# New step order and load order without products of zeros, and the routing-weight product on GpSimd, in an eight-core hybrid layer

**Trace summary.** The page is one execution under the profiler, slowest core; times in us unless marked ns, Lnnn a source line. Parts: engine busy times, 40 slices in busy tenths (PEclk is TensorE's granted clock), DMA queues, the critical chain, the costliest instruction groups (busy, mean ns, idle before and its releaser), DMA issues.

```text
span 715.7 us, 17492 instructions; the slowest of 8 cores (702.0 to 715.7 us)
## 1 busy us (share of the span) xinstructions
PE 625.7 (87%) x7604; PEld 382.2 (53%) x7614; DVE 453.2 (63%) x918; ACT 201.0 (28%) x349; POOL 201.4 (28%) x163
## 2 busy tenths in 40 slices
PE   6899898998999999978699988756668899989996
PEld 2386355665566565645455555444334556546564
DVE  3453887878686787766469943458894258863333
ACT  1232524233533323334023321100212122323332
POOL 1013586914612410003313231320113013312322
PEclk9765767776877999989789997755689999999999
DMA  8500004000012013220522120020014011021210
GB/s 247 190 1 0 1 1 132 2 2 0 1 35 58 16 31 69 35 88 2 108 81 69 44 62 3 4 39 28 0 61 105 33 34 47 30 78 61 70 60 30
DMA packets 35551, 35.03 MB, mean 49 GB/s; under 512 B 19601, under 2 KB 25554, under 8 KB 34962
## 3 DMA queue, kind: packets, MB, share of 16 engines
q1 hardware_dynamic: 35474, 33.91, 17.4%
HBM read 30.62 MB, written 3.28 MB: 47 GB/s over the span
## 4 chain that ended last, share of the span: by engine, by line
PE 34%; DVE 12%; issue 6%; ACT 2%; POOL 1%; DMA 1%; SPq 0%; POOLq 0%; DVEq 0%; ACTq 0%
PE bank L366 15%; PE bank L403 7%; PE bank L1532 3%; PE bank L1555 2%; DVE fb_h L582 1%; PE bank L1603 1%; PE bank L359 1%; DVE fb_th L573 1%; DVE k_raw L1802 1%; PE bank L1591 1%; POOL fb_hp L486 1%; PE bank L1543 1%; DVE inverses L1777 1%; PE bank L1577 1%; PE bank L1620 1%
## 5 line engine op out<-in xcount | busy, mean ns | idle before, releaser
L486 POOL TENSOR_TENSOR fb_hp<-fb_h,fb_hp 128x512 f16<-128x512 f32 x54 | 65.2, 1208 | 212.3 <-ACT fb_hp L475 212.3
L403 PE MATMUL bank<-WD,fb_hp 128*128 128x256 f16 x648 | 84.6, 282 | 5.3 <-POOL fb_hp L486 5.3
L403 PEld LDWEIGHTS bank<-WD,fb_hp 128*128 128x128 f16 x648 | 63.7, 101 | 27.5 <-POOL fb_hp L486 10.1
L573 DVE TENSOR_TENSOR fb_th<-fb_th,fb_spread 128x512 f32<-128x512 f32 x48 | 33.9, 706 | 56.3 <-ACT fb_th L467 54.1
L366 PE MATMUL bank<-fb_xt,WU 128*128 128x512 f16 x216 | 58.9, 409 | 5.6 <-DVE fb_h L582 5.6
L475 ACT CAST fb_hp<-fb_h 128x512 f16<-128x512 f32 x54 | 33.4, 618 | 95.6 <-DVE fb_h L582 94.9
L366 PE MATMUL bank<-fb_xt,WG 128*128 128x512 f16 x216 | 58.8, 404 | 0.0
L284 POOL TENSOR_TENSOR ve<-ve,consts 128x1 f32<-128x1 f32 (+1 forms) x20 | 17.9, 894 | 138.5 <-DVE ve L279 138.5
L467 ACT ACTIVATE fb_th<-bank,FS 128x512 f32<-128x512 f32 x54 | 37.1, 686 | 67.4 <-PE bank L366 67.3
L582 DVE SCALAR_TENSOR_TENSOR fb_h<-bank,FU,fb_th 128x512 f32<-128x512 f32 x54 | 40.5, 750 | 15.2 <-PE bank L366 9.1
L366 PEld LDWEIGHTS bank<-fb_xt,WU 128*128 128x128 f16 x216 | 21.3, 104 | 34.1 <-DVE fb_h L582 8.0
(11 more groups left out here) (311 smaller groups left out, 1184.6 us busy)
## 6 DMA issues: line engine op xcount, KB each, us to landing
fb_spread<-fb_weights SPq DMA_DIRECT2D x48, 256.0 KB, 3.2
up<-fa_weights SPq DMA_DIRECT2D x12, 256.0 KB, 4.2
gate_down<-in_gate SPq DMA_DIRECT2D x1, 2304.0 KB, 15.7
up<-in_up SPq DMA_DIRECT2D x1, 2304.0 KB, 21.5
gate_down<-in_down SPq DMA_DIRECT2D x1, 2304.0 KB, 11.8
X<-in_x SPq DMA_DIRECT2D x2, 512.0 KB, 13.4
WR<-in_w_rkvo SPq DMA_DIRECT2D x1, 1024.0 KB, 6.4
gate_down<-fa_weights SPq DMA_DIRECT2D x4, 256.0 KB, 3.8
```

What stands on the lines that cost most here:

```text
L403: last = pe.matmul((YA, YB)[t // 2][:, (t % 2) * C:(t % 2) * C + C], self.hp[:, e % 2, ph, t * P:t * P + P], WD[:, pw, e, :], start=e == 0 ...
L486: eng.tensor_tensor(self.hp[:, e % 2, 1, :], self.h[:, :], self.hp[:, e % 2, 0, :], ALU.subtract)\
L573: dve.tensor_tensor(th, th, self.spread[r % SLOTS], ALU.mult).then_inc(self.s["wd"], 1)
```

**Old kernel.**

- time, median of 3 runs: 718.95 us (716.02 to 725.27)
- profiled execution: 717.51 us, span of its slowest core 715.7 us
- busy, slowest core: TensorE 625.7 us, VectorE 453.2, GpSimd 201.4, ScalarE 201.0
- chain that ended last: TensorE 34%, VectorE 12%, issue 6%
- granted TensorE clock, all cores: 0.839 to 0.884
- the same by stretch, slowest core: 20 to 40 us 0.69; 40 to 60 us 0.59; 80 to 200 us 0.73; 250 to 300 us 1.00; 460 to 500 us 0.52; 640 to 680 us 1.00

**Task.**

```python
# x: (16, 512, 256). Layer: x += attn_a(norm(x)); x += moe(norm(x)); x += attn_b(norm(x)); x += moe(norm(x))
def _route(x2d, router_weight, e_bias):          # per token: 4 of 16 experts, from 2 of 4 groups
    scores = sigmoid(x2d @ router_weight.T)
    ...
    tw = take_along_axis(scores, tidx, axis=1)
    return tidx, tw / (sum(tw, -1) + 1e-20) * 2.5
def _moe_forward(...):
    g = einsum('th,eih->tei', x, gate_w)         # every expert is computed for every token
    u = einsum('th,eih->tei', x, up_w)
    yo = einsum('tei,ehi->teh', silu(g) * u, down_w)
    routed = einsum('te,teh->th', combine, yo)   # combine: (tokens, 16), zero where not chosen
    return routed + shared                       # shared: 2 more experts, without a weight
def attn_a(x, ...):   # RWKV: mixes of x and its shift (w, k, v, r), a decay, chunks of 64 with a 16x16 state a head
    ...
def attn_b(x, ...):   # delta rule: chunks of 32 here, a triangular system per chunk and head, a 32x32 state a head
    ...
```

**Modification.** Both lists of steps are new: among others the squares and norms of the expert weights and the statistics of row 1 stand earlier in stage 1, and in stage 2 the second expert run opens among the last inversions and no longer inside the cross steps. All 55 products of zeros are gone. Row 1 of x is loaded before the gate and up weights, the layer-norm vectors after them. VectorE's `dve_up` no longer multiplies with the routing weight; GpSimd's new `pool_weigh` does, in place, at the same item. The wait for v at the first `intra` is new. The diff, with the middle of the lists left out:

```diff
--- before.py
+++ after.py
@@ -33,64 +33,64 @@
 SCHEDULE_1 = """
-    norm_x.0 decay_weights mix_in.0*16 mix_first.0*13 mix.0.0 squares.0 use.0.0*7 mix.0.1 norms_sum.0 norm_x.1
-    squares.1 use.0.1 decay_rates.0 mix.0.2 norms_sum.1 rates_first.0 use.0.2 norms_root norms_turn norms_max
-    factors scale.0.0 decays.0 mix.0.3 scale.0.1 high.0.0 high.0.1 scale.1.0 use.0.3*7 mix_in.1 prep.0
-    spread_first.0 decayed_first.0 products.0 scale.1.1 args.0.0 low.0.0.0 low.0.0.1 mix_first.1 scores.0.0
-    spread_next.0.0 mix.1.0 intra.0.0*1 low.0.1.0 inter.0.0 norm_y.0.0 args.0.1 low.0.1.1 scores.0.1 turn_y.0.0
...
-    ffn_turn.0 route.0*7 +1 spread_first.1 rank_groups.0 +3 scores.1.0 +2 decayed_first.1 products.1
-    rank_experts.0 +2 weigh.0 intra.1.0 +2 spread_next.1.0 +2 parts.0 inter.1.0 norm_y.1.0 args.1.1 +3
...
+    norm_x.0 squares.0 norm_x.1 decay_weights mix_in.0 norms_sum.0 squares.1 mix_first.0 mix.0.0 mix.0.1
+    norms_sum.1 norms_root use.0.0 mix.0.2 use.0.1 norms_turn norms_max factors decay_rates.0 mix.0.3
+    rates_first.0 use.0.2 scale.0.0 use.0.3 scale.0.1 scale.1.0 mix_in.1 decays.0 prep.0 spread_first.0
+    decayed_first.0 products.0 args.0.0 scores.0.0 intra.0.0 spread_next.0.0 inter.0.0 high.0.0 mix_first.1
+    low.0.0.0 mix.1.0 args.0.1 norm_y.0.0 mix.1.1 turn_y.0.0 scores.0.1 high.0.1 spread_next.0.1 scale.1.1
...
+    scores.1.1 ffn_turn.0 route.0 +1 rank_groups.0 +1 spread_next.1.1 rank_experts.0 weigh.0 turn_y.1.0 +2
+    args.1.2 project_y.1.0 +2 scores.1.2 parts.0 +4 intra.1.1 spread_next.1.2 inter.1.1 norm_y.1.1 norm_x1.1.0
...
 SCHEDULE_2 = """
...
-    outputs.0.15 invert.1.13.0 finish.0.2.3 invert.1.13.1 finish.0.1.4 invert.1.14.0 finish.0.2.4 invert.1.14.1
-    turn_out.0.3 finish.0.3.0 invert.1.15.0 finish.0.3.1 finish.0.3.2 invert.1.15.1 finish.0.3.3 cross.1.0.0
-    project.1.1 finish.0.3.4 cross.1.0.1 cross.1.1.0 cross.1.1.1 cross.1.2.0 ffn_turn.1 route.1 cross.1.2.1 +2
-    cross.1.3.0 +1 cross.1.3.1 rank_groups.1 cross.1.4.0 +1 rank_experts.1 weigh.1 cross.1.4.1 +2 cross.1.5.0 +1
-    cross.1.5.1 cross.1.6.0 +3 parts.1 +1 cross.1.6.1 cross.1.7.0 +1 cross.1.7.1 +5 values_turn.1.0 +11
...
+    invert.1.11.1 finish.0.2.4 finish.0.3.0 finish.0.3.1 finish.0.3.2 finish.0.3.3 finish.0.3.4 project.1.1
+    invert.1.12.0 invert.1.12.1 invert.1.13.0 invert.1.13.1 invert.1.14.0 invert.1.14.1 invert.1.15.0 ffn_turn.1
+    route.1 invert.1.15.1 rank_groups.1 cross.1.0.0 +2 rank_experts.1 weigh.1 +3 cross.1.0.1 parts.1 +2
+    values_turn.1.0 cross.1.1.0 cross.1.1.1 cross.1.2.0 +2 cross.1.2.1 +3 cross.1.3.0 cross.1.3.1 cross.1.4.0 +1
...
@@ -492,9 +492,14 @@
 
             def on_gpsimd(self, pool):
                 return {"g": lambda k, e, a: self.lo_step(pool, True, k, e - 1) if e > 0 and a == 0 else None,
+                        "u": lambda k, e, a: self.pool_weigh(pool, k, e) if a == 0 and e >= NS else None,
                         "d": lambda k, e, part: self.lo_step(pool, True, k, e) if (e, part) == (NE - 1, 0) else None}
 
-
+            def pool_weigh(self, pool, k, e):
+                r = e - NS
+                self.wait(pool, self.gated, k, e + 1)
+                self.wait(pool, f"spread{r % SLOTS}", k, 16 * (r // SLOTS + 1))
+                pool.tensor_tensor(self.th[:, :], self.th[:, :], self.spread[r % SLOTS], ALU.mult).then_inc(self.s["wd"], 1)
 
             def dve_turn(self, dve, k):
 
@@ -565,12 +570,6 @@
 
                 th = self.th[:, :]
                 if a < NH - 1:
-                    if e >= NS:
-                        r = e - NS
-                        self.wait(dve, self.gated, k, e + 1)
-
-                        self.wait(dve, f"spread{r % SLOTS}", k, 16 * (r // SLOTS + 1))
-                        dve.tensor_tensor(th, th, self.spread[r % SLOTS], ALU.mult).then_inc(self.s["wd"], 1)
                     return
                 if e < NS:
                     self.wait(dve, self.gated, k, e + 1)
@@ -712,13 +711,12 @@
                                      (DW1[:, :, :], decay_w1.rearrange("(a p) n -> p a n", p=P)),
                                      (DW2, decay_w2), (TD, time_decay.unsqueeze(0)), (UC[:, :], u_col)):
                         sp.dma_start(dst, src).then_inc(ld_mix, 16)
-                    for dst, src in ((WR[:, :, :, :], w_rkvo.rearrange("f (a p) n -> p f a n", p=P)),
-                                     (LNA[:, :, :], ln_a.rearrange("p (f a) -> p f a", a=NH)),
-                                     (CC16[:, :], c16)):
-                        sp.dma_start(dst, src).then_inc(ld_proj, 16)
+                    sp.dma_start(WR[:, :, :, :], w_rkvo.rearrange("f (a p) n -> p f a n", p=P)).then_inc(ld_proj, 16)
+                    sp.dma_start(X[1][:, :, :], x_rows[1]).then_inc(x_in[1], 16)
+                    sp.dma_start(CC16[:, :], c16).then_inc(ld_proj, 16)
                     sp.dma_start(G32, gate.rearrange("(a p) n -> p a n", p=P)).then_inc(w_in[0], 16)
                     sp.dma_start(U32v, up.rearrange("(a p) n -> p a n", p=P)).then_inc(w_in[1], 16)
-                    sp.dma_start(X[1][:, :, :], x_rows[1]).then_inc(x_in[1], 16)
+                    sp.dma_start(LNA[:, :, :], ln_a.rearrange("p (f a) -> p f a", a=NH)).then_inc(ld_proj, 16)
                     sp.dma_start(WRT[:, :, :], router.rearrange("(a p) n -> p a n", p=P)).then_inc(ld_route, 16)
                     sp.dma_start(EB[:, :], e_bias.unsqueeze(0).to_broadcast([P, E])).then_inc(ld_route, 16)
 
@@ -1204,6 +1202,8 @@
                             dve.sem_inc(late.empty(("score", row, i, n)), 1)
 
                     def intra(row, i):
+                        if i == 0:
+                            dve.wait_ge(R[row]["v"], 2)
                         b = late.wait_fill(dve, ("diag", row, i))
                         link(dve.tensor_tensor(DV[:, :], b[:, 0:C], VV[row][:, i, :], ALU.mult))
                         dve.sem_inc(late.empty(("diag", row, i)), 1)
```

More of the change, by code:

```diff
@@ L41 @@
[L41 to L45, removed]
@@ L46 @@
-    rates_first.1 turn_y.0.3 project_y.0.3 down_parts.0 norm_x1.0.3 down_parts.1 use.1.3 prep.1 args.1.0
-    ffn_turn.0 route.0*7 +1 spread_first.1 rank_groups.0 +3 scores.1.0 +2 decayed_first.1 products.1
-    rank_experts.0 +2 weigh.0 intra.1.0 +2 spread_next.1.0 +2 parts.0 inter.1.0 norm_y.1.0 args.1.1 +3
-    scores.1.1 turn_y.1.0 +6 spread_next.1.1 project_y.1.0 intra.1.1 norm_x1.1.0 +1 inter.1.1 norm_y.1.1 +2
-    args.1.2 +1 scores.1.2 turn_y.1.1 +2 project_y.1.1 intra.1.2 norm_x1.1.1 +1 spread_next.1.2 inter.1.2
@@ L51 @@
-    norm_y.1.2 args.1.3 +3 scores.1.3 turn_y.1.2 +2 project_y.1.2 intra.1.3 norm_x1.1.2 inter.1.3 +2 norm_y.1.3
-    +4 turn_y.1.3 +2 project_y.1.3 +35 norm_x1.1.3 +32 ffn_out.0
+    norm_x.0 squares.0 norm_x.1 decay_weights mix_in.0 norms_sum.0 squares.1 mix_first.0 mix.0.0 mix.0.1
+    norms_sum.1 norms_root use.0.0 mix.0.2 use.0.1 norms_turn norms_max factors decay_rates.0 mix.0.3
+    rates_first.0 use.0.2 scale.0.0 use.0.3 scale.0.1 scale.1.0 mix_in.1 decays.0 prep.0 spread_first.0
+    decayed_first.0 products.0 args.0.0 scores.0.0 intra.0.0 spread_next.0.0 inter.0.0 high.0.0 mix_first.1
@@ new lines @@
+    low.0.0.0 mix.1.0 args.0.1 norm_y.0.0 mix.1.1 turn_y.0.0 scores.0.1 high.0.1 spread_next.0.1 scale.1.1
+    high.1.0 low.0.0.1 use.1.0 project_y.0.0 intra.0.1 inter.0.1 args.0.2 norm_y.0.1 turn_y.0.1 low.0.1.0
+    low.0.1.1 norm_x1.0.0 scores.0.2 high.1.1 project_y.0.1 intra.0.2 inter.0.2 decay_rates.1 mix.1.2
+    spread_next.0.2 norm_y.0.2 args.0.3 scores.0.3 turn_y.0.2 low.1.0.0 low.1.0.1 project_y.0.2 low.1.1.0
+    low.1.1.1 intra.0.3 inter.0.3 rates_first.1 use.1.1 use.1.2 down_norms.0 prep.1 down_norms.1 down_square
@@ new lines @@
+    norm_y.0.3 mix.1.3 decays.1 turn_y.0.3 norm_x1.0.1 norm_x1.0.2 use.1.3 spread_first.1 decayed_first.1
+    down_most.0 down_most.1 project_y.0.3 args.1.0 down_turn down_max products.1 down_root scores.1.0
+    norm_x1.0.3 down_scale spread_next.1.0 intra.1.0 inter.1.0 down_parts.0 down_parts.1 norm_y.1.0 args.1.1
+    scores.1.1 ffn_turn.0 route.0 +1 rank_groups.0 +1 spread_next.1.1 rank_experts.0 weigh.0 turn_y.1.0 +2
+    args.1.2 project_y.1.0 +2 scores.1.2 parts.0 +4 intra.1.1 spread_next.1.2 inter.1.1 norm_y.1.1 norm_x1.1.0
@@ L53 @@
+    +1 args.1.3 +2 turn_y.1.1 +2 project_y.1.1 +4 scores.1.3 +1 intra.1.2 inter.1.2 +5 norm_y.1.2 +3 turn_y.1.2
+    +3 project_y.1.2 intra.1.3 inter.1.3 +1 norm_y.1.3 +7 norm_x1.1.1 +3 turn_y.1.3 +33 norm_x1.1.2 +28
+    project_y.1.3 +5 norm_x1.1.3 ffn_out.0
 """
 SCHEDULE_2 = """
-    norm_x2.0 ffn_turn.0 route.0 +1 rank_groups.0 +2 project_in.0 +2 project.0.0 rank_experts.0 +1 project.0.2
-    +4 keys_turn.0.0 +1 weigh.0 +1 keys_turn.0.1 keys_sum.0.0 keys_sum.0.1 rates.0 keys_scale.0.0 parts.0
@@ L57 @@
[L57 to L76, removed]
@@ L82 @@
[L82 to L91, removed]
@@ L92 @@
-    finish.1.2.4 finish.1.3.4 +5 ffn_turn.2 +3 route.2 +1 rank_groups.2 +8 rank_experts.2 +3 weigh.2 +6 parts.2
-    +4 ffn_out.1 +108 ffn_out.2
```

(39 more changed lines are left out.)

**Effect.** The kernel now needs 3.7% more time.

| | before | after |
|---|---|---|
| median of all runs (5 each) | 718.95 us | 768.38 us (742.75 to 779.32) |
| time as a ratio to the kernel before | 1 | 1.0369, 95% interval 1.0275 to 1.0463 |
| spans of the 8 cores in the profiled execution | 702.0 to 715.7 us | 724.6 to 741.0 us |
| busy on the slowest core | TensorE 625.7, VectorE 453.2, GpSimd 201.4 | TensorE 603.7, VectorE 410.9, GpSimd 283.2 |
| chain that ended last, GpSimd's share | 1% | 8% |

The change made the kernel 3.7% slower. (The median of all five runs is higher than that, because in three of them some cores ran at a lower clock; every ratio here leaves such runs out.)

What follows compares the result with a forecast made beforehand. The prediction took TensorE to set the pace through most of the kernel, busy for 625.7 of 715.7 us. Its terms summed as 719 + 6 - 8 - 4 + 0.5 = about 713 us, between 697 and 733.

Steps and rivals of the forecast that it cites:

- The start: First stage: ScalarE waits for the late layer-norm load until near 30 us, about 18.5 us late; first stage about +6 us.
- 5 for norm sums in the hole: First stage: TensorE does one set of weight-norm sums while it waits for the late start; 5 us given back.
- 8 for the zeros: First stage: 26 of 55 removed products of zeros cost 12 us of TensorE time; 8 us of it counted as gain.
- VectorE's relief: Second stage, among inversions and finishing steps: 32 weight products, 22.6 us, leave VectorE; a third on the path, -8 us.
- The earlier items of the second expert run: Second stage: expert items of the second run placed earlier, beside the inversions, may give another -4 us; called a guess.
- The tail: Pure expert tail: GpSimd's extra 0.5 us per item hides, the 3.9 us period stays; only the last item shows +0.5.
- The strongest way to the other side: Full 18.5 us late start, lower first-stage clock, GpSimd holding items back in mixed parts: about 736 us; over 2% slower: 0.20.

**Why the prediction was wrong.**

The prediction was 713 us, a small gain. The kernel became 3.7% slower (1.0275 to 1.0463).

**The main cause is the new order, of steps and loads.** With both new lists and the new load order but the product back on VectorE the kernel took 739.55 us, 2.9% more than before: that is most of the 3.7%. It has two parts of about the same size. The first stage alone cost 1.4%, and all of that was its start: with the steps of the start and the layer-norm load back in their old places it was gone (1.0002). The second list cost about 1.5% more (1.0293 over 1.0143, worked out), and its loss sits between the first delta states of the two rows, 134.3 us where it was 127.0 with the new first stage alone. Put back in the changed kernel, with the product left on GpSimd, the old second list gave 1.0208 instead of 1.0369, which agrees. Moving only the routing of the second expert run ahead of the cross steps cost 0.5% and 3.8 us there; what the rest of that section's loss belongs to stays open.

**GpSimd's product costs too, 1.7% by itself (1.0096 to 1.0243).** On top of the new first stage it is 0.6% (1.0208 over 1.0143), on top of both new orders 0.7% (1.0369 over 1.0293). The intervals overlap each time, so its part in the whole change is between nothing and about 1.8%.

**The start, a step of the prediction: the wait right, what was given back wrong.** It said that ScalarE would wait for the layer-norm load until about 30 us and be 18.5 us late; the first work came at 30.74 us and the copies at 34.78 instead of 15.75, 19.0 us late. The load was not alone in this: the squares now stand ahead of the copies, and ScalarE waited until 24.39 us for the gate weights that they need, and only the 5.06 us behind that for the load. As an estimate from these rows, either move alone would have made the copies 14 to 15 us late. The load was issued behind 4.6 MB of expert weights. The Trainium skill's page "DMA: Bandwidth & Descriptors", section "Queues, rings and completion order", says that each of the 16 DMA engines takes descriptors in the order of its ring; the trace agrees, with 2 KB taking 19.3 us to land:

```profile
LNA<-in_ln_a SPq DMA_DIRECT2D x1, 2.0 KB, 19.3
```

Of the 18.5 us the prediction gave back 5 for norm sums in the hole and 8 for the zeros, +6 net. Stage 1 did end 3.6 to 5.0 us later, so the net looks right, but that is luck. The norm sums did not run in the hole: they need the squares, which waited themselves, and ran from 37.61 to 45.42 us, behind the copies. The first products of the mixed input came at 47.04 us instead of 19.89, 27 us late and not 18.5. The same new first stage with the old start ended stage 1 at 304.4 us instead of 313.0, so of these 27 us the start cost 8.6 there, and 9.0 us in the time (728.90 against 719.94). Taking only the zeros out (56; the prediction counted 55) gave 720.07 and 721.97 us, so a gain of 8 us is not seen. Nor did the zeros at the start do nothing: without zeros the first 36 norm sums took 7.84 us on seven of the 8 cores and 6.08 on one, with them 4.38 to 4.79. What the later zeros cost by themselves stays open.

**VectorE's relief, a step of the prediction: wrong sign.** It took 22.6 us of freed VectorE time and counted a third, -8 us. With only the product moved, the section where row 0's inversion and the expert items run together grew by 3.2 us, and the stretch from row 1's first delta state to the opening of the last expert run by 3.2 too. Two things worked against the relief. First, GpSimd slows VectorE: there 16 products, 11.3 us, left VectorE, but it was busy only 4.7 us less, since 30 products of the inversion with both operands in SBUF took 16.0 us instead of 10.3. In the changed kernel, where the items stand elsewhere among the inversions, this is smaller, 11.5 to 12.7 us on the 8 cores (the slowest core's row):

```profile
L1774 DVE TENSOR_TENSOR k_raw<-inverses,problems 128x1 f32<-128x1 f32 (+14 forms) x30 | 11.6, 428 | 0.4
```

The same lists with the product on VectorE, 8.8 to 9.8 us:

```profile
L1779 DVE TENSOR_TENSOR k_raw<-inverses,problems 128x1 f32<-128x1 f32 (+14 forms) x30 | 8.8, 337 | 0.3
```

The timeline of another core of the changed kernel shows two of them:

```profile
371.38 1.34 DVE L1774 TENSOR_TENSOR k_raw<-inverses,problems 128x64 f32<-128x64 f32 x2
371.49 1.16 POOL L486 TENSOR_TENSOR fb_hp<-fb_h,fb_hp 128x512 f16<-128x512 f32 x1 [1.51 <-ACT fb_hp L475]
...
372.61 1.27 POOL L502 TENSOR_TENSOR fb_th<-fb_th,fb_spread 128x512 f32<-128x512 f32 x1
```

Two such products of 128x64 take 0.36 us where GpSimd is idle (kernel before):

```profile
490.93 0.36 DVE L1774 TENSOR_TENSOR k_raw<-inverses,problems 128x64 f32<-128x64 f32 x2
```

and here they take 1.34, and end when GpSimd's instruction does (372.72 and 372.65 us). The Trainium skill's page "SBUF — State Buffer", section "Who interferes with whom", says that a VectorE instruction with two SBUF inputs contends with a GpSimd instruction that reads SBUF, over a port pair that is locked exclusively; by the same section a reduction does not contend on trn2. Both agree with the trace: the reductions of the same inversion took 5.7 us with and without the product on GpSimd. In the tail GpSimd was at work for 1.15 us of each 3.90 us expert before and for 2.43 us after, so VectorE has twice as much to run into. Second, the product sits in each item's chain: in the changed kernel between 313 and 640 us VectorE waited for it for 42.8 us (35.5 to 42.8 on the 8 cores), more than it had for the activation and the up products in the kernel before, 24.2 us (21.9 to 26.8). After (us, times, longest):

```profile
DVE fb_h L581 <- POOL fb_th L502: 42.8, 17, 4.3
...
DVE fb_h L581 <- PE bank L366: 4.4, 5, 1.4
```

Before:

```profile
DVE fb_th L573 <- ACT fb_th L467: 15.1, 11, 2.7
...
DVE fb_h L582 <- PE bank L366: 9.1, 8, 2.8
```

Not every wait costs time, and how the cost divides between the two was not measured apart.

**The earlier items of the second expert run, a step of the prediction: wrong sign.** It guessed -4 us; the new second list cost about 1.5%. VectorE was the engine in demand in the inversions (10.65 of 12 us busy from 486 us on in the kernel before), and the new list put the routing's ranks ahead of the cross steps, which the second delta scan waits for. That move alone took 10.6 us more ahead of the cross steps and gave 7.4 us back in them. The stretch in which VectorE was busiest (from and to, length, busy us of TensorE, its weight loads and VectorE, then the others):

```profile
486.20:498.20 12.00, 6.91 (x314) 5.33 (x318) 10.65 (x64) 0.74 (x2) 0.54 (x1) 0.50 0.02 4
```

**The tail, a step of the prediction: right.** The expert period stayed at 3.90 us, as the 0.92 us of slack took the longer product. Only the last item shows it: TensorE's wait ahead of its last down products grew from 1.57 to 2.19 us, 0.6 us against 0.5 predicted. Before:

```profile
710.24 1.48 PE L403 MATMUL bank<-WD,fb_hp 128*128 128x256 f16 x12 [1.57 <-POOL fb_hp L486]
```

After:

```profile
735.48 1.48 PE L403 MATMUL bank<-WD,fb_hp 128*128 128x256 f16 x12 [2.19 <-POOL fb_hp L486]
```

The end of the kernel from the opening of the last run grew by 1.3 us (1.6 with the product moved alone), so about 1 us more lies elsewhere in that run; where stays open.

The strongest way to the other side, as the prediction named it, was the late start paid in full, a lower granted clock without the zeros, and GpSimd holding items back, 736 us. It was close in its time, and it lacked the second list. Its clock did not come: the granted clock of the cores was 0.839 to 0.884 before and 0.858 to 0.897 after.

**What to carry to other kernels.**

In this kernel a 2 KB load that a semaphore counts together with others landed as late as the weights queued ahead of it: before a load is moved down, look for every engine that waits for the full count. Look as well at the first step in each engine's own order: here ScalarE's first step needed a 2.3 MB load, and this alone would have held it until 24.39 us. Work taken from VectorE to GpSimd is not freed one to one: list what VectorE does in that time with two SBUF operands, and count GpSimd's added busy time against it. When a new order moves a block of one engine's work ahead of a dependent chain, part of the block's length is paid on the chain, however idle the other engines are: here about 3 of 10.6 us, as the rest was work that the chain had waited for before.

**What the runs showed of the hardware that was not expected.**

TensorE's granted clock, as the traces here have it, does not tell how fast it runs after a pause. In the kernel after, from 40 to 80 us (the clock is the number before the last two):

```profile
40.00:80.00 40.00, 37.00 (x111) 24.04 (x112) 19.04 (x39) 6.72 (x7) 7.02 (x4) 1.00 0.00 1
```

the granted clock is 1.00, yet the 36 weight-norm products took 7.81 and 7.84 us, as long as the 7.77 us that the kernel before needed in a stretch granted 0.51. There, the first 36 took 4.59 us in a stretch granted 0.89, after TensorE had been busy for 12.1 of the first 20 us:

```profile
34.39 4.59 PE L737 MATMUL bank<-one,WD 128*128 128x1 f32 x36
...
48.12 7.77 PE L737 MATMUL bank<-one,WD 128*128 128x1 f32 x36
```

The granted clock of these two stretches:

```profile
34.39:38.98 4.59, 4.59 (x38) 4.59 (x37) 3.91 (x12) 0.00 (x0) 0.23 (x1) 0.89 0.02 4
48.12:55.89 7.77, 7.77 (x38) 7.77 (x37) 2.05 (x3) 0.00 (x0) 1.05 (x2) 0.51 0.00 1
```

In the kernel after, TensorE had done only 8 short transposes in the 37 us before its first 36. So in these traces a stretch that follows idling is read from the durations of known matmuls and not from the clock column.

The second surprise is the size of GpSimd's hold on VectorE: two instructions that take 0.36 us together took 1.34.
